# Two block-diagonal spreads of an attention tile moved from ScalarE and TensorE to VectorE copies

## The chip, the core and the metric

The kernel runs on one core of one Trainium2 chip. The engines named are TensorE (PE, its weight loads PEld), VectorE (DVE), ScalarE (ACT), GpSimd (POOL) and SyncE (SP, which issues the DMAs here). The metric is the device time of one execution in microseconds: 1706.17 us is the median of three runs of the kernel before (1702.48, 1706.17, 1710.71).

## The reference, cut to what matters

Four blocks run one after the other on x of shape 4 x 512 x 128, each with a residual and a layer norm: sparse attention, a mixture of 16 experts with 4 chosen per token, a selective scan with 16 states, and a top-1 mixture of 8 experts. The change lies in the attention. A query sees its last 64 positions and 32 more that an index score picks:

```python
_, idx = jax.lax.top_k(I, kk)                       # 96 positions: 64 local, 32 picked
key_c = (c_kv @ W_uk)[bi, idx].reshape(B_, L_, kk, N_HEAD, D_HEAD)
value = (c_kv @ W_uv)[bi, idx].reshape(B_, L_, kk, N_HEAD, D_HEAD)
scores = (jnp.einsum('bhld,bhlkd->bhlk', q_c, k_c) + jnp.einsum('bhld,blkd->bhlk', q_r, key_r)) * scale
attn = jax.nn.softmax(scores.astype(jnp.float32), axis=-1).astype(v.dtype)
out = jnp.einsum('bhlk,bhlkd->bhld', attn, v)
```

The picked keys and values differ from query to query, so their two products are small: 8 heads by 32 picked keys for each query.

## The kernel before, in words

Each of the 4 batch rows is cut into 4 attention tiles of 128 queries, 16 tiles in all. Every engine has a hand-written program in order, cut into phases by `yield`. `rows_loop` runs batch row 0's attention alone; then, for the batch rows 1, 2 and 3, `weave` takes one phase of the attention of row b and one phase of the rest (experts, scan, top-1 experts) of row b-1 in turn, on every engine; at the end the rest of row 3 runs alone. A tile has 14 phases. So within a woven batch row the four tiles lie beside different work: tile 0 beside the experts, tile 1 beside the last experts and the inputs of the scan, tile 2 beside the scan itself, tile 3 beside the end of the scan and the top-1 experts. There is no scheduler: what stands behind a waiting instruction on its engine waits with it.

The steps of a tile that matter, with their names:

- `QA` (queries by head, 128 queries on the partitions) is transposed by VectorE in blocks of 32 into `QT` (L1424, phase 7). `QT` holds 4 groups of 32 queries, one on each group of 32 partitions. `spread_query` on ScalarE (L1010) copies each group into its own 8 columns of 32 in `QBD` (phase 7, 4 copies of 32 partitions x 512). The rest of `QBD` stays zero, so that one matmul handles 4 queries at once.
- In phases 8 to 11 the picked rows are gathered: TensorE spreads the indices (L677), ScalarE copies them out (`ib`, L1018), VectorE compares them (`onehot`, L1433), TensorE multiplies (L692, `pick`), ScalarE copies the result into `G` (L1032), VectorE turns and transposes it into `GT`.
- In phase 12 TensorE multiplies `QBD` with `GT` (L721): the picked scores. In phase 13 VectorE subtracts the maximum (`SRd`, L1472), ScalarE takes the exponent (`PR`, L1036).
- In phase 14 VectorE sums `PR` (L1477). TensorE transposes and spreads `PR` by 32 small matmuls with a slice of the identity into bank 0 (L733), ScalarE copies that in 4 pieces into `PBD` (L1040), TensorE multiplies `PBD` with `G` (L740), ScalarE copies the result into `RO` (L1048), and SyncE sends `RO` through a bounce buffer (L450, L454). The next tile's first matmuls on TensorE (L578) wait for `RO`.

Of the rest these lines are named later: the experts' sigmoid on ScalarE (L1074 to L1078, L1099) with VectorE's L1564, L1570 and L1576 and TensorE's L802 and L805, the scan on VectorE (L1657 scan, L1648 and L1667 products), the row norm's input L1680, and the top-1 experts' TensorE L891 and VectorE L1744.

Of the kernel before, what the change touches and what calls it, by code (L numbers as in the profile page):

```python
# [13 lines left out]
ALU = mybir.AluOpType  # L14
ACT = mybir.ActivationFunctionType
AX = mybir.AxisListType
# [3 lines left out]
NT = L // P  # L20
# [51 lines left out]
def build(nc, x, w128, w64, consts, setup_c, out, at128, at64, atc, ats):  # L72
    with ExitStack() as ctx:
# [6 lines left out]
        def signal(name, per, unit=1, first=0):  # L80
            s = Signal(semaphore(name), per, unit, first)
            signals[name] = s
            return s

        signals = {}
        bank = [ctx.enter_context(nc.psum_tensor(f"bank{n}", [P, 512], F32)) for n in range(8)]
# [30 lines left out]
        ident = co("ident")  # L117
# [38 lines left out]
        PR = sb("PR", [P, 8, 32])  # L156
        PT = sb("PT", [P, 8, 32])
        muq, qr_c, qr_s = SR, SRd, PT
        krot = PR[:, :, :].rearrange("p (s n) c -> p s n c", s=2)
        QA = sb("QA", [P, NH, 2, 32])  # L160
# [3 lines left out]
        QT = sb("QT", [P, NH, 2, NCOL])  # L164
        QBD = sb("QBD", [P, NCOL, 2, 4, NH])
# [8 lines left out]
        PBD = sb("PBD", [P, 8, 4, 4, NH])  # L174
# [120 lines left out]
        qt_ok = signal("query_columns_ready", NT)  # L295
        qbd_ok = signal("query_columns_spread", NT)
        psum_ok = signal("picked_prob_sums_ready", NT)
        pbd_ps = signal("picked_probs_spread_in_psum", NT)
# [127 lines left out]
        def _(sp):  # L426
# [7 lines left out]
            def tiles(b, last=False):  # L434
# [4 lines left out]
                for i in range(NT):  # L439
# [4 lines left out]
                    sp.wait_ge(psum_ok.sem, psum_ok.at(b, i + 1))  # L444
# [66 lines left out]
        def _(pe):  # L511
# [53 lines left out]
            def tiles(b):  # L565

                for i in range(NT):
# [147 lines left out]
                    pe.wait_ge(qbd_ok.sem, qbd_ok.at(b, i + 1))  # L715
# [12 lines left out]
                    pe.wait_ge(pr_ok.sem, pr_ok.at(b, i + 1))  # L728
                    pe.sem_inc(hold_pe, 1)
                    of_bb = ident.rearrange("p (a b h) -> p b a h", a=4, b=4)  # L730
                    for xx in range(8):
                        for bb in range(4):
                            m = mm(bank[0][32 * bb:32 * bb + 32, 256 + 32 * xx:288 + 32 * xx], PR[:, xx, :], of_bb[:, bb, :, :],  # L733
                                   start=True, stop=True, skip_group_check=True)
                    m.then_inc(pbd_ps.sem, pbd_ps.up())
# [177 lines left out]
        def _(act):  # L913
# [27 lines left out]
            def tiles(b):  # L941

                for i in range(NT):
# [61 lines left out]
                    def spread_query():  # L1005
                        act.wait_ge(qt_ok.sem, qt_ok.at(b, i + 1))
                        if i >= 1:
                            act.wait_ge(sr_ps.sem, sr_ps.at(b, i))
                        for bb in range(4):
                            m = A(QBD[32 * bb:32 * bb + 32, :, :, bb, :].rearrange("p t k h -> p k t h"),  # L1010
                                  QT[32 * bb:32 * bb + 32, :, :, :].rearrange("p h k t -> p k t h"), ACT.Copy)
                        m.then_inc(qbd_ok.sem, qbd_ok.up())

# [9 lines left out]
                    spread_query()  # L1023
# [14 lines left out]
                    act.wait_ge(pbd_ps.sem, pbd_ps.at(b, i + 1))  # L1038
                    for bb in range(4):
                        m = A(PBD[32 * bb:32 * bb + 32, :, :, bb, :],  # L1040
                              bank[0][32 * bb:32 * bb + 32, 256:512].rearrange("p (x a h) -> p x a h", x=8, a=4), ACT.Copy)
                    m.then_inc(pbd_ok.sem, pbd_ok.up())
# [211 lines left out]
        def _(dve):  # L1254
# [79 lines left out]
            def tiles(b):  # L1334
# [12 lines left out]
                for i in range(NT):  # L1347
# [74 lines left out]
                    if i >= 1:  # L1422
                        dve.wait_ge(qbd_ok.sem, qbd_ok.at(b, i))
                    dve.transpose(QT[:, :, :, :], QA[:, :, :, :]).then_inc(qt_ok.sem, qt_ok.up())  # L1424
# [52 lines left out]
                    dve.tensor_reduce(RO[:, :, 33], PR[:, :, :], AX.X, ALU.add).then_inc(psum_ok.sem, psum_ok.up())  # L1477
# [331 lines left out]
PER = {"vec": 121, "vec2": 70, "vec_k": 6, "act": 8, "act2": 33, "act_k": 2}  # L1809
# [92 lines left out]
```

## Time and profile before

| | value |
|---|---|
| median of 3 runs | 1706.17 us |
| the profiled execution's own time | 1706.17 us |
| its span, first to last instruction | 1704.3 us |
| TensorE busy | 975.1 us, 57% |
| VectorE busy | 1121.1 us, 66% |
| ScalarE busy | 649.0 us, 38% |
| GpSimd busy | 120.6 us, 7% |
| granted TensorE clock, mean | 0.722 of full speed |

The profile's page gives for each engine its busy time, then the groups of equal instructions with their busy time, the mean of one and the idle time of their engine just before them. The busy shares are averages over stages: batch row 0's attention alone ends shortly before 300 us, the three woven batch rows follow at a distance of some 400 us, and the rest of row 3 alone begins at about 1470 us. A time in a timeline row is counted from the start of the span.

### The profile page before, as it was taken

The numbers are of one execution on the slowest core, as the hardware profiler recorded it, in microseconds if no ns is written. First come the engines' busy times: TensorE is split into PE (matmuls) and PEld (weight loads), VectorE is DVE, ScalarE is ACT, GpSimd is POOL, SyncE is SP. The second block draws the span as 40 slices with busy tenths as digits, with TensorE's granted clock in tenths as the row PEclk, the third lists the DMA queues.
The fourth block names the chain that finished last, engine by engine and source line by source line (L and its number), as shares of the span: only waits on it lengthen the run. The fifth ranks groups of instructions, "written<-read, shape, count | busy, mean of one in ns | idle before, by whom it ended". The sixth has DMA issues, their size and how long they took to land. (4 is left out here: it accounts for less than half of the span.)

```text
span 1704.3 us, 30971 instructions
## 1 busy us (share of the span) xinstructions
PE 975.1 (57%) x11296; PEld 609.3 (36%) x11296; DVE 1121.1 (66%) x2695; ACT 649.0 (38%) x1338; POOL 120.6 (7%) x168
## 2 busy tenths in 40 slices
PE   3565564566446566466547567466646667363454
PEld 2444452344224243243324235244424335131112
DVE  4345562466699974555689876446769986434995
ACT  2443442545443331354634331254735322244220
POOL 0000000021001000021101000002100100020000
PEclk8556775777668787677757777678957877675686
DMA  3000000200212100200022200020012200111220
GB/s 118 1 8 8 8 2 14 51 8 2 59 39 71 48 2 8 49 17 8 5 66 76 70 1 3 12 51 8 2 58 63 80 15 2 36 28 51 74 74 6
DMA packets 48745, 55.44 MB, mean 33 GB/s; under 512 B 21200, under 2 KB 27344, under 8 KB 48400
## 3 DMA queue, kind: packets, MB, share of 16 engines
q1 hardware_dynamic: 48592, 53.42, 12.4%
q8 instruction: 93, 1.52, 0.4%
q14 instruction: 60, 0.49, 0.1%
HBM read 49.73 MB, written 3.67 MB: 31 GB/s over the span
## 5 line engine op out<-in xcount | busy, mean ns | idle before, releaser
L692 PE MATMUL bank<-tparts,onehot 128*128 128x64 bf16 x3840 | 165.5, 211 | 76.9 <-DVE onehot L1433 76.7
L692 PEld LDWEIGHTS bank<-tparts,onehot 128*128 128x128 bf16 x3840 | 155.8, 110 | 100.8 <-issue 56.2
L1657 DVE TENSOR_TENSOR_SCAN SG<-big 128x512 f32<-128x512 f32 x128 | 150.2, 1215 | 6.8 <-DVE GT L1449 2.1
L1433 DVE TENSOR_SCALAR onehot<-ib,CO 128x512 bf16<-128x512 f16 x320 | 106.1, 394 | 69.1 <-ACT ib L1018 61.8
L1018 ACT ACTIVATE ib<-bank 128x512 f16<-128x512 f32 x128 | 75.5, 596 | 131.8 <-PE bank L677 131.4
L847 PE MATMUL bank<-XP,CO 128*128 128x512 f32 x128 | 84.0, 791 | 60.5 <-DVE XP L1667 60.2
L847 PE MATMUL bank<-CV,CO 128*128 128x512 f32 x128 | 89.2, 835 | 50.0 <-DVE CV L1667 50.0
L974 ACT ACTIVATE relu_s<-bank,nml 128x192 f32<-128x192 f32 (+1 forms) x128 | 52.9, 425 | 159.8 <-DVE nml L1396 159.8
L1148 ACT ACTIVATE big<-DEL,Aneg 128x512 f32<-128x512 f32 x128 | 84.7, 716 | 66.3 <-DVE SG L1657 55.4
L1219 POOL TENSOR_TENSOR g_s<-G,trig 128x128 f32<-128x128 f32 x64 | 41.1, 642 | 907.4 <-ACT G L1032 907.4
L515 PE MATMUL bank<-CO,relu_s 128*128 128x128 f32 (+2 forms) x256 | 46.5, 343 | 68.5 <-ACT relu_s L974 68.5
L802 PE MATMUL bank<-XRT,W 128*128 128x512 f32 (+1 forms) x72 | 55.6, 864 | 48.3 <-DVE SG L1570 47.7
L1648 DVE TENSOR_TENSOR big<-DU,BC 128x1024 f32<-128x1024 f32 x64 | 78.1, 1220 | 0.4
L1010 ACT ACTIVATE QBD<-QT 32x512 f32<-32x512 f32 x64 | 69.8, 1090 | 6.6 <-DVE QT L1424 6.0
L721 PE MATMUL bank<-GT,QBD 128*32 128x32 f32 x2048 | 31.2, 238 | 69.7 <-DVE GT L1449 69.7
L1391 DVE TENSOR_REDUCE ml<-bank 128x2 f32<-128x384 f32 (+1 forms) x64 | 33.7, 568 | 50.3 <-PE bank L612 32.6
L1564 DVE SCALAR_TENSOR_TENSOR SG<-bank,SG 128x512 f32<-128x512 f32 (+1 forms) x32 | 22.1, 690 | 67.2 <-ACT SG L1078 65.5
L515 PEld LDWEIGHTS bank<-CO,relu_s 128*128 128x128 f32 (+2 forms) x256 | 36.3, 162 | 78.4 <-issue 76.9
L847 PEld LDWEIGHTS bank<-XP,CO 128*128 128x128 f32 x128 | 28.1, 241 | 100.4 <-DVE XP L1667 51.6
L677 PE MATMUL bank<-ident_h,idxh 128*128 128x128 f16 x512 | 60.2, 252 | 5.4 <-ACT PLT L991 5.4
L847 PEld LDWEIGHTS bank<-CV,CO 128*128 128x128 f32 x128 | 29.1, 252 | 89.1 <-DVE CV L1667 65.3
L1242 POOL TENSOR_TENSOR HT<-SG,big 128x512 f32<-128x512 f32 x28 | 36.1, 1290 | 334.2 <-DVE SG L1576 202.3
(307 smaller groups left out, 2149.1 us busy)
## 6 DMA issues: line engine op xcount, KB each, us to landing
BC<-bc_rows SPq DMA_DIRECT2D x128, 256.0 KB, 4.4
big<-comb_rows SPq DMA_DIRECT2D x8, 1024.0 KB, 9.9
rows_bounce<-RO SPq DMA_DIRECT2D x256, 8.5 KB
W<-w SPq DMA_DIRECT2D x1, 2818.0 KB, 15.3
RB<-rows_bounce SPq DMA_DIRECT2D x16, 136.0 KB, 2.1
X<-x SPq DMA_DIRECT2D x4, 256.0 KB, 2.8
out<-CV SPq DMA_DIRECT2D x4, 256.0 KB, 2.3
big<-w SPq DMA_DIRECT2D x1, 576.0 KB, 8.0
```

The lines of the kernel that those rows point to most:

```text
L515: return pe.transpose(o, i_, ident[0:k, 0:k])
L677: m = mm(bank[r % 2][:, q * P:(q + 1) * P], idxh[:, t:t + 1].to_broadcast([P, P]), ident_h[:, :], start=True, stop=True)
L692: m = mm(bank[2 + c % 2][:, (4 * (r % 2) + q) * 64:(4 * (r % 2) + q + 1) * 64], onehot[:, r % 2, kt, q * P:(q + 1) * P], tparts[:, kt, par ...
L802: mm(bank[k0][0:rows, :], wg, XRT[:, :], start=True, stop=True).then_inc(ga_ps.sem, ga_ps.up())
L847: mm(bank[5 + j][:, :], ident, hC[(n - 1) % 2][:, j, :], start=(n == 1), stop=(n == DS)).then_inc(ysum.sem, ysum.up())
L974: m = A(PL[:, hh, c0:224], sc, ACT.Exp, scale=SCALE, bias=nml[:, h:h + 1], accum_out=ll[:, h:h + 1])
L1010: m = A(QBD[32 * bb:32 * bb + 32, :, :, bb, :].rearrange("p t k h -> p k t h"), QT[32 * bb:32 * bb + 32, :, :, :].rearrange("p h k t -> p ...
L1018: A(ib[:, r % 2, :], bank[r % 2][:, :], ACT.Copy).then_inc(ib_sb.sem, ib_sb.up())
L1148: A(dA[:, n % 2, j, :], DEL[:, j, :], ACT.Exp, scale=Aneg[:, j, n:n + 1]).then_inc(dA_ok.sem, dA_ok.up())
L1433: m = TS(onehot[:, r % 2, kt, :], ib[:, r % 2, :], co("pos")[:, kt:kt + 1], None, ALU.is_equal)
L1648: TT(dBu[:, n % 2, :, :], DU[:, :, :], BC[:, n % ROWS_AHEAD, 0:1, :].to_broadcast([P, 2, L]), ALU.mult).then_inc(dBu_ok.sem, dBu_ok.up())
L1657: m = dve.tensor_tensor_scan(hs[:, j, :], dA[:, n % 2, j, :], dBu[:, n % 2, j, :], 0.0, ALU.mult, ALU.add)
```

## The change

The query spread moves from ScalarE to VectorE: after the transpose into `QT` VectorE waits for it and makes the same four copies of 32 partitions x 512. The probability spread loses its 32 matmuls (two passes each) and the four ScalarE copies; VectorE transposes `PR` into `PT` in blocks of 32 and makes sixteen copies of 32 partitions x 64 into `PBD`. Each goes from one group of 32 partitions (`a`) to another (`bb`). Four signals go away, with the waits of TensorE, ScalarE, VectorE and SyncE on them.

```diff
@@ sync @@
-                    sp.wait_ge(psum_ok.sem, psum_ok.at(b, i + 1))
                     sp.wait_ge(ro_sb.sem, ro_sb.at(b, i + 1))
@@ tensor @@
                     pe.wait_ge(gt_ok.sem, gt_ok.at(b, i + 1))
-                    pe.wait_ge(qbd_ok.sem, qbd_ok.at(b, i + 1))
...
-                    pe.wait_ge(pr_ok.sem, pr_ok.at(b, i + 1))
-                    pe.sem_inc(hold_pe, 1)
-                    of_bb = ident.rearrange("p (a b h) -> p b a h", a=4, b=4)
-                    for xx in range(8):
-                        for bb in range(4):
-                            m = mm(bank[0][32 * bb:32 * bb + 32, 256 + 32 * xx:288 + 32 * xx], PR[:, xx, :], of_bb[:, bb, :, :],
-                                   start=True, stop=True, skip_group_check=True)
-                    m.then_inc(pbd_ps.sem, pbd_ps.up())
                     pe.wait_ge(pbd_ok.sem, pbd_ok.at(b, i + 1))
@@ scalar @@
-                    def spread_query():
-                        act.wait_ge(qt_ok.sem, qt_ok.at(b, i + 1))
-                        if i >= 1:
-                            act.wait_ge(sr_ps.sem, sr_ps.at(b, i))
-                        for bb in range(4):
-                            m = A(QBD[32 * bb:32 * bb + 32, :, :, bb, :].rearrange("p t k h -> p k t h"),
-                                  QT[32 * bb:32 * bb + 32, :, :, :].rearrange("p h k t -> p k t h"), ACT.Copy)
-                        m.then_inc(qbd_ok.sem, qbd_ok.up())
...
                     spread(0)
                     spread(1)
                     local_out_t(1)
-                    spread_query()
                     yield
...
-                    act.wait_ge(pbd_ps.sem, pbd_ps.at(b, i + 1))
-                    for bb in range(4):
-                        m = A(PBD[32 * bb:32 * bb + 32, :, :, bb, :],
-                              bank[0][32 * bb:32 * bb + 32, 256:512].rearrange("p (x a h) -> p x a h", x=8, a=4), ACT.Copy)
-                    m.then_inc(pbd_ok.sem, pbd_ok.up())
@@ vector @@
-                    if i >= 1:
-                        dve.wait_ge(qbd_ok.sem, qbd_ok.at(b, i))
-                    dve.transpose(QT[:, :, :, :], QA[:, :, :, :]).then_inc(qt_ok.sem, qt_ok.up())
+                    dve.transpose(QT[:, :, :, :], QA[:, :, :, :]).then_inc(vec.sem, vec.up())
+                    dve.wait_ge(vec.sem, vec.now(b))
+                    for bb in range(4):
+                        m = CP(QBD[32 * bb:32 * bb + 32, :, :, bb, :].rearrange("p t k h -> p k h t"),
+                               QT[32 * bb:32 * bb + 32, :, :, :].rearrange("p h k t -> p k h t"))
...
                     dve.wait_ge(pr_ok.sem, pr_ok.at(b, i + 1))
-                    dve.tensor_reduce(RO[:, :, 33], PR[:, :, :], AX.X, ALU.add).then_inc(psum_ok.sem, psum_ok.up())
+                    dve.tensor_reduce(RO[:, :, 33], PR[:, :, :], AX.X, ALU.add)
+                    dve.transpose(PT[:, :, :], PR[:, :, :]).then_inc(vec.sem, vec.up())
+                    dve.wait_ge(vec.sem, vec.now(b))
+                    for a in range(4):
+                        for bb in range(4):
+                            m = CP(PBD[32 * bb:32 * bb + 32, :, a, bb, :], PT[32 * a:32 * a + 32, :, 8 * bb:8 * bb + 8])
+                    m.then_inc(pbd_ok.sem, pbd_ok.up())
```

In the instructions' order the line numbers of the changed program are smaller, since lines were taken out above them; a row "ISA" is a wait or an increment. VectorE beside the experts, tile 0 of a woven batch row, before (L1424 makes `QT`, L1570 and L1576 belong to the experts):

```order
L1564 SCALAR_TENSOR_TENSOR SG<-bank,SG 128x512
L1566 ISA
L1424 STREAM_TRANSPOSE QT<-QA 128x512
L1569 ISA
L1570 TENSOR_TENSOR SG<-SG,bank 128x512
```

And in the changed program:

```order
L1543 SCALAR_TENSOR_TENSOR SG<-bank,SG 128x512
L1545 ISA
L1393 STREAM_TRANSPOSE QT<-QA 128x512
L1394 ISA
L1396 COPY QBD<-QT 32x2x8x32 x4
L1548 ISA
L1549 TENSOR_TENSOR SG<-SG,bank 128x512
```

The four copies stand between the transpose and the experts' product. VectorE beside the scan, at the end of tile 2 of a woven batch row, before (L1667 and L1657 belong to the scan):

```order
L1667 TENSOR_TENSOR CV<-SG,BC 128x1024
L1668 ISA
L1476 ISA
L1477 TENSOR_REDUCE RO<-PR 128x8
L1654 ISA
L1655 ISA
L1657 SCALAR_TENSOR_TENSOR SG<-big 128x512 x2
```

And in the changed program:

```order
L1646 TENSOR_TENSOR CV<-SG,BC 128x1024
L1647 ISA
L1449 ISA
L1450 TENSOR_REDUCE RO<-PR 128x8
L1451 STREAM_TRANSPOSE PT<-PR 128x256
L1452 ISA
L1455 COPY PBD<-PT 32x8x8 x16
L1633 ISA
L1634 ISA
L1636 SCALAR_TENSOR_TENSOR SG<-big 128x512 x2
```

The transpose and the sixteen copies stand between the sum of the probabilities and the next step of the scan. TensorE at the end of tile 3 of a woven batch row, before (L891 belongs to the top-1 experts):

```order
L891 MATMUL bank<-W,XRT 128x512
L728 ISA
L733 MATMUL bank<-CO,PR 32x32 x32
L736 ISA
L740 MATMUL bank<-G,PBD 32x32 x32
L890 ISA
L891 MATMUL bank<-W,XRT 128x512
```

And in the changed program:

```order
L877 MATMUL bank<-W,XRT 128x512
L722 ISA
L726 MATMUL bank<-G,PBD 32x32 x32
L876 ISA
L877 MATMUL bank<-W,XRT 128x512
```

The spreading matmuls are gone; the matmuls on `PBD` still stand ahead of the top-1 experts' next product.

## Rows read from the trace of the kernel before

**Rows 1.** Busy time by stage: start:end, us, PE, PEld, DVE, ACT, POOL (instructions), PEclk, DMA, GB/s

```profile
500.00:600.00 100.00, 61.64 (x699) 35.28 (x700) 92.37 (x146) 36.58 (x69) 7.93 (x8) 0.77 0.25 62
```

**Rows 2.** Groups of ScalarE: line, operation, xcount | busy us, mean ns | idle before

```profile
L1010 ACT ACTIVATE QBD<-QT 32x512 f32<-32x512 f32 x64 | 69.8, 1090 | 6.6 <-DVE QT L1424 6.0
...
L1018 ACT ACTIVATE ib<-bank 128x512 f16<-128x512 f32 x128 | 75.5, 596 | 131.8 <-PE bank L677 131.4
...
L1040 ACT ACTIVATE PBD<-bank 32x256 f32<-32x256 f32 x64 | 23.9, 373 | 11.8 <-PE bank L733 11.2
```

**Rows 3.** Timeline, batch row 0, tile 0: start us, us, instruction [idle before]

```profile
62.02 0.35 DVE L1433 TENSOR_SCALAR onehot<-ib,CO 128x512 bf16<-128x512 f16 x1 [5.75 <-ACT ib L1018]
...
63.59 4.31 ACT L1010 ACTIVATE QBD<-QT 32x512 f32<-32x512 f32 x4
...
64.75 0.61 PE L677 MATMUL bank<-ident_h,idxh 128*128 128x128 f16 x4
...
67.93 1.09 ACT L1018 ACTIVATE ib<-bank 128x512 f16<-128x512 f32 x2
68.56 0.84 DVE L1433 TENSOR_SCALAR onehot<-ib,CO 128x512 bf16<-128x512 f16 x2 [4.63 <-ACT ib L1018]
```

**Rows 4.** Timeline, batch row 0, end of tile 0

```profile
83.96 0.42 ACT L1036 ACTIVATE PR<-SRd 128x256 f32<-128x256 f32 x1 [6.37 <-DVE SRd L1472]
84.48 0.42 DVE L1477 TENSOR_REDUCE RO<-PR 128x8 f32<-128x256 f32 x1 [0.55 <-ACT PR L1036]
...
87.34 1.08 PE L740 MATMUL bank<-G,PBD 128*32 128x32 f32 x64 [1.73 <-ACT PBD L1040]
```

**Rows 5.** Timeline, beside the experts (batch row 1, tile 0)

```profile
332.96 0.69 DVE L1570 TENSOR_TENSOR SG<-SG,bank 128x512 f32<-128x512 f32 x1 [1.88 <-ACT SG L1099]
...
334.94 1.12 PE L802 MATMUL bank<-XRT,W 128*128 128x512 f32 x2
...
338.97 0.60 ACT L1074 ACTIVATE SG<-bank 128x512 f32<-128x512 f32 x1
...
365.97 0.42 DVE L1477 TENSOR_REDUCE RO<-PR 128x8 f32<-128x256 f32 x1
...
369.81 0.75 PE L740 MATMUL bank<-G,PBD 128*32 128x32 f32 x64 [2.06 <-ACT PBD L1040]
```

**Rows 6.** Timeline, beside the scan's inputs (batch row 1, tile 1)

```profile
408.35 0.68 DVE L1570 TENSOR_TENSOR SG<-SG,bank 64x512 f32<-64x512 f32 x1 [1.73 <-ACT SG L1099]
...
442.64 0.41 DVE L1477 TENSOR_REDUCE RO<-PR 128x8 f32<-128x256 f32 x1
443.55 1.08 PE L740 MATMUL bank<-G,PBD 128*32 128x32 f32 x64 [1.72 <-ACT PBD L1040]
```

**Rows 7.** Timeline, beside the scan (batch row 1, tile 2)

```profile
505.37 2.30 DVE L1657 TENSOR_TENSOR_SCAN SG<-big 128x512 f32<-128x512 f32 x2
...
556.45 0.42 DVE L1477 TENSOR_REDUCE RO<-PR 128x8 f32<-128x256 f32 x1
...
556.79 2.33 DVE L1657 TENSOR_TENSOR_SCAN SG<-big 128x512 f32<-128x512 f32 x2
```

**Rows 8.** Timeline, beside the top-1 experts (batch row 1, tile 3)

```profile
613.54 0.69 DVE L1680 TENSOR_TENSOR Y<-bank,XR 128x512 f32<-128x512 f32 x1 [1.29 <-PE bank L854]
...
658.01 0.75 PE L740 MATMUL bank<-G,PBD 128*32 128x32 f32 x64 [1.72 <-ACT PBD L1040]
658.39 0.42 DVE L1477 TENSOR_REDUCE RO<-PR 128x8 f32<-128x256 f32 x1
...
659.86 3.16 DVE L1744 SCALAR_TENSOR_TENSOR Y<-bank,gate,Y 128x128 f32<-128x128 f32 x8 [1.04 <-PE bank L891]
```

**Rows 9.** Timeline, small VectorE instructions of the set-up and of the keys

```profile
12.96 0.28 DVE L1767 COPY WQ<-big 64x256 f32<-64x256 f32 x1
...
28.96 0.63 DVE L1277 TENSOR_TENSOR PR<-table,trig 128x64 f32<-128x64 f32 x4
29.63 0.22 DVE L1282 TENSOR_TENSOR QB<-PR 128x64 f32<-128x64 f32 x1
```

More of the change, by code:

```diff
@@ L294, in build @@
         pr_ok = signal("picked_probs_ready", NT)
[L295 to L298, printed above, removed]
         pbd_ok = signal("picked_probs_spread", NT)
@@ L1806, in build @@
             assert s.k == s.per, f"{name} rises {s.k} times in a batch row, not {s.per}"
-PER = {"vec": 121, "vec2": 70, "vec_k": 6, "act": 8, "act2": 33, "act_k": 2}
+PER = {"vec": 129, "vec2": 70, "vec_k": 6, "act": 8, "act2": 33, "act_k": 2}
 SET_SIN = 5
```

## The prediction, made before the run

> **What bounds the kernel now.** I read the busy time by stage first, then the groups of ScalarE, then the timeline at both edited places in each of the 16 tiles. The busy table shows that no engine is full over the whole span, but beside the scan VectorE is busy for 92 of 100 us [rows 1]; what is added to it there is added to the time. Elsewhere tiles run on chains: an engine sits idle until another hands over. The groups show what ScalarE gives up: 64 query copies of 1090 ns and 64 probability copies of 373 ns, 5.9 us per tile, 94 us in all [rows 2]. That is an engine with room, so the timelines must say how much of it anybody waits for. They also give the slack of VectorE at the place of the new copies: it waits 5.75 us in batch row 0 [rows 3], 1.88 us beside the experts [rows 5], 1.73 us in tile 1 [rows 6], nothing beside the scan, where the scan starts at once [rows 7], and 1.29 us in tile 3 [rows 8].
>
> **The two unknown prices.** Call q the time of the four query copies on VectorE, c that of the sixteen probability copies. No row of before shows either.
>
> For q, a VectorE instruction of 512 elements takes 0.69 us [rows 5], and I add 0.03 for the step to the next: 4 x 0.72 = 2.9 us. Below: a copy of 256 elements takes 0.28 and an instruction of 64 takes 0.22 [rows 9], so 192 elements more cost 0.06 and 512 would take about 0.36, q = 1.5. Above: ScalarE's 1.09 for the same tensor with its long steps [rows 2], q = 4.4. I take 2.9, the row of the same engine and size.
>
> For c, 64 elements take 0.22 us alone, and four such in a row 0.63, that is 0.16 each, since they overlap [rows 9]. Do the sixteen overlap? Each writes another group of 32 partitions than the one ahead of it. ScalarE's rows bear on that: two full-width copies in a row take 1.09 where one takes 0.596, an overlap of 0.1; but its four query copies, each on another group, take 4.31, four times 1.08, with none [rows 2, 3]. So I take 16 x 0.22 = 3.5 us. Below: 16 x 0.16 = 2.5. Above: the 0.28 of the small copy [rows 9], 16 x 0.28 = 4.5. The Trainium skill, VectorE: DVE Perf Modes, section "Two Vector instructions with no wait between them", says that an instruction which starts its input or output in another quadrant than the last one starts only after all earlier ones have finished; by that rule c is the 3.5, without it the 2.5, and ScalarE's rows agree with it in kind.
>
> **The query spread, tile by tile.** Four tiles alone (batch row 0): the copies lie under VectorE's 5.75 us of waiting, cost nothing, and would cost their 2.9 if that cover were gone. The gain: TensorE's index spread ends at 65.36 and its ScalarE copy starts at 67.93, behind the query copies [rows 3]: 2.5 us late. The second spread and the copy of `G` are next late, which leaves 1.9. In tiles 1 to 3 the picks are two, three and four times as long and take up the wait: I count 0.9, 0.8 and 0.6. Sum -4.2.
>
> Three tiles beside the experts: the copies pass the 1.88 of slack [rows 5] by 1.0, so L1570, L802 behind it and all after them are 1.0 later. In return ScalarE's L1074, which starts at 338.97 behind the query copies though L802 is done at 336.06, can start at 337.1: -1.9 each [rows 5], -5.7.
>
> Three tiles 1: slack 1.73 [rows 6], so VectorE is 1.15 late; ScalarE is free earlier. These nearly cancel, I count +0.4 each: +1.2.
>
> Three tiles beside the scan: no slack, +2.9 each, +8.7. Three tiles 3: slack 1.29 [rows 8], +1.6 each, +4.8. ScalarE's relief is worth nothing in these six, since VectorE or the picks come last.
>
> Sum of the query spread: -4.2 - 5.7 + 1.2 + 8.7 + 4.8 = +4.8.
>
> **The probability spread, tile by tile.** The new path from the start of the sum L1477 to the start of L740 is 0.34 for the sum, 0.42 for a transpose of 256 elements (as the sum of 256 takes [rows 4]), 0.04 for the wait behind it (as from L1277 to L1282 [rows 9]), 0.10 for the hand-over to TensorE (as from `PR` to the sum [rows 4]), and c: 0.90 + c = 4.4 us. Behind L740 stand `RO` and with it the next tile's first matmuls, and whatever TensorE and ScalarE have queued from the rest.
>
> Alone: L1477 starts at 84.48, L740 at 87.34, 2.86 later [rows 4]. New 4.4: +1.5 each, +6.0. Beside the experts: 365.97 to 369.81, 3.84, because the ScalarE copies stood behind the experts' sigmoid [rows 5]; +0.5 each, +1.5. Tile 1: L1477 starts only 0.91 before L740 [rows 6], because the old path did not need VectorE; +3.5 each, +10.5. Beside the scan VectorE itself is the path: today the scan follows the sum by 0.34 [rows 7], now transpose, hand-over and copies come between: +0.46 + c = +4.0 each, +12. Tile 3: L740 starts 0.38 before the sum [rows 8], VectorE being busy with L1744; the new start is 4.7 to 4.8 later, and TensorE's L891, for which L1744 waits 1.04 already [rows 8], is queued behind it: +4.7 each, +14.1.
>
> Sum of the probability spread: 6.0 + 1.5 + 10.5 + 12 + 14.1 = +44.1. The removed matmuls and the removed SyncE wait give nothing of their own: the matmuls are the first part of the old path, which is replaced whole, and SyncE waits for `RO`, which comes later.
>
> **The sum.** +4.8 + 44.1 = +49, against the profiled execution's own 1706.2 (span 1704.3 and 1.9 around it), which is also the median: 1755 us.
>
> **Rivals.**
> 1. The copies overlap, c = 2.5: every tile is 1.0 cheaper, 16 us: 1739. For it: VectorE's own four in 0.63 [rows 9]. Against: those stay on the same partitions.
> 2. The query copies are slow because of their steps: each element goes 256 bytes beyond the last. q = 4.4, +1.5 in the 12 woven tiles, +18: 1773. For it: ScalarE's 1090 against 596 ns for as many elements [rows 2]. The Trainium skill, Advanced Engine Details and Errata, "Memory Cachelines", has accesses that leave a 16-byte line pay a penalty; the ScalarE rows agree.
> 3. The query copies run at the small copy's rate, q = 1.5: -1.0 and -0.4 in tiles 0 and 1, -1.4 and -1.4 in tiles 2 and 3, three times: -13: 1742.
> 4. Hidden: outside the scan the idle third of VectorE takes everything in. Left are 3 x (2.9 + 4.0) = 20.7 beside the scan, less the gains 4.2 and 5.7: 1717; with both lower prices the scan's part is 3 x 4.5 = 13.5: 1710. Against: the waits of tiles 1 and 3 stand in a row with `RO`.
> 5. Faster: ScalarE is what the 13 tiles outside the scan wait for, and its whole 5.9 us come off in each, 76 us, instead of the net 3.9 counted above for the query spread of these tiles: 1706 + 49 + 4 - 76 = 1683. It decides once more than 53 of the 76 come back. For it: the 4.63 of waiting behind the query copies [rows 3]. Against: of that 4.63 at most 2.5 are ScalarE's, by the end of the spread matmul.
>
> **How the numbers follow.** Chances: forecast 0.39 (own range 1745 to 1765: 0.4 on c in 16 tiles and 0.3 on q in 12, 6 and 4 us either way), rival 1 0.20, rival 2 0.15, rival 3 0.10, rival 4 0.10, rival 5 0.06. The lower prices together give 1755 - 16 - 13 = 1726, the upper ones 1755 + 18 + 16 = 1789. The range runs from 1722 to 1783: it leaves out rival 5, most of rival 4 and the top. A difference of 0.5% (8.5 us) is about what a measurement of this kernel tells from none. Slower by more: forecast, rivals 1 to 3 and half of rival 4, 0.89. Within: 0.05, the other half. Faster: 0.06.
>
> **What would show it.** In the profile after: the sixteen copies in a tile take 3.5 us from first to last (2.5: rival 1), the four 2.9 (4.4 or 1.5: rivals 2, 3). Beside the scan each tile is 6.9 us longer and VectorE busier. In tiles 1 and 3 L740 (then L726) starts 3.5 and 4.7 later, its idle time put down to VectorE's `PBD`. In batch row 0 the wait before the second pair of comparisons shrinks from 4.63 to about 2. The prediction is wrong in its core if those waits of tiles 1 and 3 are there and the batch rows are no longer than before.

## The result, and the profile after

The changed kernel takes 1751.64 us (median of 4 runs, 1744.23 to 1755.93), the kernel before 1705.82 us beside it: a ratio of 1.0262, with a 95% interval of 1.0241 to 1.0284. The forecast was 1755. The profiled execution of the changed kernel has a span of 1750.8 us, 46.5 us more than before.

The groups of the changed kernel (line, operation, xcount | busy us, mean ns | idle before):

```profile
L1396 DVE COPY QBD<-QT 32x512 f32<-32x512 f32 x64 | 38.6, 602 | 1.2
L1455 DVE COPY PBD<-PT 32x64 f32<-32x64 f32 x256 | 48.8, 191 | 3.9
L726 PE MATMUL bank<-G,PBD 128*32 128x32 f32 x1024 | 16.7, 236 | 99.8 <-DVE PBD L1455 99.8
```

The same product in the kernel before:

```profile
L740 PE MATMUL bank<-G,PBD 128*32 128x32 f32 x1024 | 14.5, 217 | 28.8 <-ACT PBD L1040 28.6 <-issue 0.2
```

VectorE took over 64 and 256 copies, 87 us of work, for the 94 us that ScalarE gave up [rows 2]. TensorE stood idle 99.8 us ahead of the second product, all of it put down to `PBD`; before it was 28.8, and 12.5 ahead of the removed matmuls.

The timeline of the changed kernel (start us, us, instruction, idle before), in places that answer to rows 3 and 5 to 8: the query copies in batch row 0 and beside the experts, the probability copies there, the end of tile 1, the end of tile 2 beside the scan, and the end of tile 3.

```profile
57.13 2.43 DVE L1396 COPY QBD<-QT 32x512 f32<-32x512 f32 x4
62.84 0.35 DVE L1406 TENSOR_SCALAR onehot<-ib,CO 128x512 bf16<-128x512 f16 x1 [3.29 <-ACT ib L995]
...
66.85 0.35 DVE L1406 TENSOR_SCALAR onehot<-ib,CO 128x512 bf16<-128x512 f16 x1 [2.10 <-PE bank L687]
...
67.92 0.35 DVE L1406 TENSOR_SCALAR onehot<-ib,CO 128x512 bf16<-128x512 f16 x1 [0.71 <-ACT ib L995]
...
332.57 2.48 DVE L1396 COPY QBD<-QT 32x512 f32<-32x512 f32 x4
335.06 0.69 DVE L1549 TENSOR_TENSOR SG<-SG,bank 128x512 f32<-128x512 f32 x1
336.52 0.30 PE L510 MATMUL bank<-CO,OLT 128*128 128x128 f32 x1 [0.95 <-ACT OLT L968]
336.68 1.12 PE L788 MATMUL bank<-XRT,W 128*128 128x512 f32 x2
337.83 0.60 ACT L1045 ACTIVATE SG<-bank 128x512 f32<-128x512 f32 x1 [1.45 <-PE bank L788]
...
364.64 1.27 POOL L1213 TENSOR_TENSOR HT<-SG,big 128x512 f32<-128x512 f32 x1 [6.87 <-DVE SG L1555]
365.31 3.64 DVE L1455 COPY PBD<-PT 32x64 f32<-32x64 f32 x16
...
444.71 0.41 DVE L1450 TENSOR_REDUCE RO<-PR 128x8 f32<-128x256 f32 x1
445.50 3.17 DVE L1455 COPY PBD<-PT 32x64 f32<-32x64 f32 x16
448.83 1.08 PE L726 MATMUL bank<-G,PBD 128*32 128x32 f32 x64 [7.71 <-DVE PBD L1455]
...
564.19 0.42 DVE L1450 TENSOR_REDUCE RO<-PR 128x8 f32<-128x256 f32 x1
565.00 3.18 DVE L1455 COPY PBD<-PT 32x64 f32<-32x64 f32 x16
568.21 2.34 DVE L1636 TENSOR_TENSOR_SCAN SG<-big 128x512 f32<-128x512 f32 x2
568.33 1.08 PE L726 MATMUL bank<-G,PBD 128*32 128x32 f32 x64 [8.21 <-DVE PBD L1455]
...
674.00 0.42 DVE L1450 TENSOR_REDUCE RO<-PR 128x8 f32<-128x256 f32 x1
678.12 1.08 PE L726 MATMUL bank<-G,PBD 128*32 128x32 f32 x64 [7.25 <-DVE PBD L1455]
```

The four query copies take 2.45 us, the sixteen probability copies 3.18 us. Beside the experts they take 3.64 (3.54 in the last batch row), and the first copy alone makes the difference: it takes 0.65 us instead of 0.18 and ends 0.05 us behind GpSimd's product (`POOL`, L1213), which began ahead of it; the other fifteen are as long as elsewhere. From the sum to L726 it is now 4.12 us in every tile outside the experts; it was 2.86 alone, 0.91 in tile 1 and -0.38 in tile 3 [rows 4, 6, 8]. The scan, which followed the sum by 0.34 us [rows 7], now follows by 4.02.

To see where the 46.5 us arise I cut both traces at three starts in each of the 16 tiles: the transpose into `QT`, the sum of `PR`, and the second product (L740, now L726). In the table "Q" is the growth from the transpose to the sum, "P" from the sum to the product, each summed over the tiles of one kind; "between" is the growth from a product to the next tile's transpose, over the whole program, with its start and end. The first line is the prediction's sum, the others are differences of traces; the kernels below the second line are those of the experiments.

| kernel | Q alone | experts | tile 1 | scan | tile 3 | P alone | experts | tile 1 | scan | tile 3 | between | total |
|---|---|---|---|---|---|---|---|---|---|---|---|---|
| forecast | -4.2 | -5.7 | +1.2 | +8.7 | +4.8 | +6.0 | +1.5 | +10.5 | +12 | +14.1 | 0 | +49 |
| changed | -4.9 | -12.1 | +3.5 | +7.7 | +1.8 | +5.0 | +1.8 | +9.6 | +14.6 | +13.2 | +6.4 | +46.5 |
| query only | -3.7 | -10.5 | +1.7 | +8.4 | +5.6 | -0.4 | +1.5 | 0.0 | -2.9 | 0.0 | +5.9 | +5.7 |
| probability only | -1.0 | +0.2 | +0.5 | +0.3 | +3.9 | +5.0 | +1.8 | +9.6 | +14.6 | +13.2 | +8.3 | +56.3 |
| query, tile 0 only | -3.6 | -11.7 | +1.8 | +0.2 | +3.9 | -0.1 | -0.1 | +0.1 | -1.1 | 0.0 | +6.1 | -4.4 |
| the same, filled | +0.4 | -11.5 | +2.1 | +0.3 | -1.8 | +0.1 | -0.1 | -0.1 | -1.1 | 0.0 | +11.3 | -0.4 |
| probability, filled | +0.5 | +2.5 | +0.7 | -0.2 | -5.2 | +5.0 | +1.8 | +9.6 | +14.6 | +13.2 | +11.6 | +54.1 |

Each line is one execution. Executions of one kernel lie up to 19 us apart ("the same, filled" ran 12 times, from 1686.75 to 1705.66, and the slowest is the profiled one; "query only" was profiled 3 us above its median), so of the other columns a few us say nothing by themselves. The P part is the same to 0.1 us in three kernels, +44.2: it is the loss. The Q part gains 12 us beside the experts and gives 13 back in the tiles behind. The 6.4 between is in no term of the forecast; the kernels with the query spread alone have about as much.

### The profile page after: what moved, and what is told of

Its sections match the earlier page's. It is cut to its first block and busy times, and to the rows that moved or that the text cites. A ratio compares the mean times of both kernels' runs of the same rounds, so it can differ in the third digit from the quotient of the medians.

```text
span 1750.8 us, 29056 instructions
## 1 busy us (share of the span) xinstructions
PE 967.0 (55%) x10272; PEld 600.1 (34%) x10272; DVE 1214.8 (69%) x3031; ACT 556.0 (32%) x1210; POOL 118.9 (7%) x168
## 3 DMA queue, kind: packets, MB, share of 16 engines
q1 hardware_dynamic: 48592, 53.42, 12.1%
## 5 line engine op out<-in xcount | busy, mean ns | idle before, releaser
L510 PE MATMUL bank<-CO,relu_s 128*128 128x128 f32 (+2 forms) x256 | 47.0, 346 | 68.4 <-ACT relu_s L960 68.4
L788 PE MATMUL bank<-XRT,W 128*128 128x512 f32 (+1 forms) x72 | 55.7, 866 | 49.9 <-DVE SG L1549 49.2
L726 PE MATMUL bank<-G,PBD 128*32 128x32 f32 x1024 | 16.7, 236 | 99.8 <-DVE PBD L1455 99.8
L510 PEld LDWEIGHTS bank<-CO,relu_s 128*128 128x128 f32 (+2 forms) x256 | 36.5, 163 | 78.3 <-issue 76.7
L1723 DVE SCALAR_TENSOR_TENSOR Y<-bank,gate,Y 128x128 f32<-128x128 f32 x128 | 44.9, 351 | 21.2 <-PE bank L877 16.2
L1213 POOL TENSOR_TENSOR HT<-SG,big 128x512 f32<-128x512 f32 x28 | 36.2, 1292 | 342.9 <-DVE SG L1555 207.7
```

The source lines that it names most:

```text
L510: return pe.transpose(o, i_, ident[0:k, 0:k])
L788: mm(bank[k0][0:rows, :], wg, XRT[:, :], start=True, stop=True).then_inc(ga_ps.sem, ga_ps.up())
L1723: STT(out=Y2[:, i, :], in0=bank[5 + k][:, e * P:(e + 1) * P], scalar=gate[:, i, 4 * k + e:4 * k + e + 1], in1=Y2[:, i, :], op0=ALU.mult, o ...
```

## The experiments

**Each half alone.** The first kernel has only the ScalarE calls removed and the four copies on VectorE, the second only the probability spread.

```diff
-                    spread_query()
+                        m = CP(QBD[32 * bb:32 * bb + 32, :, :, bb, :]..., QT[32 * bb:32 * bb + 32, :, :, :]...)
```

> The kernel before with the query spread alone moved to VectorE. Theory (the prediction's sum with the four copies at the 2.45 us that the profile after shows instead of 2.9): -4.2 in batch row 0, -5.7 beside the experts, nothing in the tiles 1, +7.4 beside the scan, +3.5 in the tiles 3: +1, so 1707 us, a ratio of 1.000 to 1.002. Rival A (VectorE's time counts in all twelve woven tiles and ScalarE's relief in none): +29, 1.017. Rival B (most of the 46 us of the whole change came by the probability spread and this edit is a gain): -8 or more, at or below 0.995.

> The kernel before with the probability spread alone moved to VectorE. Theory (the prediction's sum with the sixteen copies at the measured 3.2 us instead of 3.5): 44.1 less 16 x 0.3 = +39, 1745 us, 1.023. If the query spread costs as rival A of the other run says, this is +17, 1.010. If both spreads only cost together, because VectorE passes its slack only when both are there, then this is below +30, 1.017, and the two runs' sum falls short of the 46 us of the whole change.

Measured: the query spread alone 1.0007 (0.9991 to 1.0023), no change, as its sum of +1 us said. The probability spread alone 1.0308 (1.0287 to 1.0328): +54 us by the medians where the theory said +39, and more than the whole change. Its P part is the 44.2 of the whole change; the other 12 us lie outside the copied stretches, 3.9 in the tiles 3 and 8.3 between. So the halves do not add up, and not for the reason that I had offered as a rival (slack that only both together pass). The trace of the same stretch of tile 3 in batch row 1 shows one thing that differs. Before, from 617.29 on, and in the probability-only kernel, from 633.57 on:

```profile
617.29 2.74 PE L692 MATMUL bank<-tparts,onehot 128*128 128x64 bf16 x48 [3.79 <-DVE onehot L1433]
...
624.65 1.56 PE L692 MATMUL bank<-tparts,onehot 128*128 128x64 bf16 x48
```

```profile
633.57 2.74 PE L689 MATMUL bank<-tparts,onehot 128*128 128x64 bf16 x48 [3.79 <-DVE onehot L1417]
...
641.97 2.62 PE L689 MATMUL bank<-tparts,onehot 128*128 128x64 bf16 x48
```

Behind the same 3.79 us of idle time the first 48 matmuls take 2.74 us in both; later ones take 1.56 us in one and 2.6 in the other. The granted clock says why. Of the kernel before these are four windows of 2 us in tile 3 of batch row 1 and of batch row 2 (start:end, us, PE, PEld, DVE, ACT, POOL, granted clock, DMA, GB/s), and then the 10 us from 5 us behind the transpose in each of the three woven batch rows:

```profile
617.53:619.53 2.00, 2.00 (x42) 2.00 (x40) 1.70 (x7) 0.00 (x0) 0.00 (x0) 0.50 0.03 8
621.53:623.53 2.00, 0.90 (x16) 0.66 (x12) 1.53 (x7) 1.43 (x3) 0.18 (x1) 1.00 0.00 0
...
1017.65:1019.65 2.00, 2.00 (x42) 2.00 (x40) 1.70 (x7) 0.00 (x0) 0.00 (x0) 0.50 0.04 8
1019.65:1021.65 2.00, 2.00 (x38) 2.00 (x36) 0.22 (x1) 0.60 (x1) 0.00 (x0) 0.50 0.00 0
...
616.53:626.53 10.00, 7.93 (x178) 7.70 (x178) 7.22 (x25) 2.85 (x7) 0.91 (x2) 0.83 0.01 3
1016.65:1026.65 10.00, 7.94 (x135) 7.71 (x136) 6.20 (x22) 2.86 (x7) 0.92 (x2) 0.67 0.01 3
1408.48:1418.48 10.00, 8.21 (x185) 7.97 (x186) 7.31 (x25) 3.04 (x8) 0.92 (x2) 0.83 0.01 2
```

TensorE is at its lower level (0.50, 1.2 GHz) behind the idle time in both; in batch row 1 it is back at the full 2.4 GHz one pick sooner than in batch row 2. The probability-only kernel has the late return twice:

```profile
632.81:642.81 10.00, 7.94 (x135) 7.71 (x136) 6.33 (x23) 2.84 (x7) 0.91 (x2) 0.67 0.01 2
1055.98:1065.98 10.00, 7.94 (x135) 7.70 (x136) 6.29 (x23) 2.85 (x7) 0.91 (x2) 0.67 0.01 2
1460.83:1470.83 10.00, 8.21 (x179) 7.97 (x180) 7.31 (x25) 2.89 (x8) 0.92 (x2) 0.83 0.01 2
```

Before, the stretch from `QT` to the sum takes 46.9 us at 0.83 and 49.7 at 0.67, with the same work in it; the probability-only kernel has 50.1 and 50.5. Some of the 6.4 between goes with the clock too. In batch row 2 the stretch ahead of tile 2 grew by 1.8 us in the changed kernel, and all of that arises at four matmuls of the scan's inputs. They took 1.87 us before, at a granted clock of 1.00, and 3.75 after, at 0.50:

```profile
857.02 1.87 PE L837 MATMUL bank<-XD,W 8*128 8x512 f32 x4 [2.44 <-ACT XD L1130]
```

```profile
879.20 3.75 PE L823 MATMUL bank<-XD,W 8*128 8x512 f32 x4 [2.22 <-ACT XD L1101]
```

**The slope of the copies.** The changed kernel with its sixteen copies made twice:

```diff
+                    m.then_inc(vec.sem, vec.up())
+                    dve.wait_ge(vec.sem, vec.now(b))
+                    for a in range(4):
+                        for bb in range(4):
+                            m = CP(PBD[32 * bb:32 * bb + 32, :, a, bb, :], PT[32 * a:32 * a + 32, :, 8 * bb:8 * bb + 8])
```

> The changed kernel with the sixteen probability copies made twice, a wait between them: 3.25 us more on VectorE per tile. Theory (these copies stand on the path in all 16 tiles): +52 us on the changed kernel, 1804 us, 1.057 of before. Rival (only the scan's tiles and tiles 3 pay, the others have idle time that takes it): 6 x 3.25 = +20, 1771, 1.038.

Measured: 1.0576 (1.0547 to 1.0605), 52 us above the changed kernel by the traces (1803.1 against 1750.8), and 51.3 of them are the P part, 3.2 in each of the 16 tiles. Every microsecond of these copies counts in every tile, in batch row 0 as beside the scan. That settles what an idle third of VectorE is worth here: nothing, since the copies stand where TensorE, `RO` and the next tile wait.

**Does a change of partition group keep copies apart?** Each copy of the changed kernel is written back to the group that it reads, so four in a row stay on one; the move between groups is left out:

```diff
-                            m = CP(PBD[32 * bb:32 * bb + 32, :, a, bb, :], PT[32 * a:32 * a + 32, :, 8 * bb:8 * bb + 8])
+                            m = CP(PBD[32 * a:32 * a + 32, :, bb, a, :], PT[32 * a:32 * a + 32, :, 8 * bb:8 * bb + 8])
```

> The changed kernel with each probability copy written back to the partitions it is read from, so that four copies in a row stay on one group of 32 partitions (the work left out is the move between groups: the attention output is another). Theory (a change of group keeps an instruction from overlapping with the one ahead): the copies take about 0.16 us each inside a group, 2.6 us for sixteen instead of 3.2, and 16 tiles are 0.6 shorter: 1742 us, 1.021 of before. Rival (the 0.2 us is the price of the copy of 64 elements wherever it goes): 3.2 us and 1752, 1.026.

Measured: 1.0113 (1.0091 to 1.0134), 25.8 us less span than the changed kernel. Its group of copies, beside that of the changed kernel shown above:

```profile
L1455 DVE COPY PBD<-PT 32x64 f32<-32x64 f32 x256 | 32.9, 185 | 1.2
```

One copy still takes 185 ns, but 256 of them fill only 32.9 us instead of 48.8. Four in a row, in this kernel and in the changed one:

```profile
82.64 0.49 DVE L1455 COPY PBD<-PT 32x64 f32<-32x64 f32 x4
```

```profile
83.55 0.78 DVE L1455 COPY PBD<-PT 32x64 f32<-32x64 f32 x4
```

Inside a group the copies start 0.10 to 0.11 us apart, each before the last has ended, and 0.19 apart where the group changes; in the changed kernel all start 0.20 apart. The theory stands and was too small: sixteen copies take 2.01 us (2.06 in the mean, with the tiles beside the experts), not 2.6. The 0.16 a copy that it and the prediction used is 0.63 divided by four; the step from start to start in that row is (0.63 - 0.22) / 3 = 0.14. The P part is 18.6 us smaller than in the changed kernel; the other 7 come from elsewhere, 6.8 of them between. By the rule of the Trainium skill that the prediction cited (VectorE: DVE Perf Modes, "Two Vector instructions with no wait between them") an instruction whose input or output starts in another group of 32 partitions is held until the earlier ones have ended; the traces agree, 0.19 and 0.20 against 0.10 us.

**The engine or the sixteen copies?** The kernel before, its 32 matmuls kept, with the four copies from PSUM on VectorE:

```diff
-                    act.wait_ge(pbd_ps.sem, pbd_ps.at(b, i + 1))
-                        m = A(PBD[32 * bb:32 * bb + 32, :, :, bb, :],
...
+                    dve.wait_ge(pbd_ps.sem, pbd_ps.at(b, i + 1))
+                        m = CP(PBD[32 * bb:32 * bb + 32, :, :, bb, :],
```

> The kernel before, its 32 spreading matmuls kept, with the four copies from PSUM into PBD made by VectorE instead of ScalarE: the same way with another engine. It splits the +54 us of the probability spread into the change of engine and the sixteen copies. Theory (both count): VectorE waits about 1.1 us for the matmuls and copies for about 1.3: nothing in batch row 0, +2 in tiles 1, +2.4 beside the scan and in tiles 3, three times: +20, 1728 us, 1.012. Rival A (the sixteen copies are all of it): 1.000. Rival B (all of it is that VectorE has its queue in the path): near the 1.031 of the probability spread alone.

Measured: 1.0159 (1.0127 to 1.0191), which is +27 us; by the medians and by the traces it is +23, where +20 was expected. The trace shows the handicap of the place, beside the scan:

```profile
555.86 0.42 DVE L1472 TENSOR_REDUCE RO<-PR 128x8 f32<-128x256 f32 x1
556.19 1.71 DVE L1475 COPY PBD<-bank 32x256 f32<-32x256 f32 x4
557.93 2.34 DVE L1657 TENSOR_TENSOR_SCAN SG<-big 128x512 f32<-128x512 f32 x2
558.05 1.08 PE L740 MATMUL bank<-G,PBD 128*32 128x32 f32 x64 [4.59 <-DVE PBD L1475]
```

The four copies take 1.71 us on VectorE, hardly more than ScalarE's 1.53, and alone in batch row 0 the path grows by 0.2 us a tile. Its P part is +20: +0.7 alone, -0.6 beside the experts, +3.8, +8.8 and +7.4 in the woven tiles 1 to 3. So nearly half of the loss comes with the engine alone, and most of that is its queue: `PBD` now waits until VectorE gets there, and the scan waits behind it. The other 24 of the 44 are the longer work, transpose and sixteen copies.

**The query spread only where VectorE waits.** Tile 0 of each batch row alone:

```diff
+                    if i < 1:
+                        dve.transpose(QT[:, :, :, :], QA[:, :, :, :]).then_inc(vec.sem, vec.up())
+                        dve.wait_ge(vec.sem, vec.now(b))
...
+                    else:
+                        dve.transpose(QT[:, :, :, :], QA[:, :, :, :]).then_inc(qt_ok.sem, qt_ok.up())
```

> The kernel before, with the query spread on VectorE in tile 0 of each batch row alone; tiles 1 to 3 keep it on ScalarE. Theory (each tile's gain or cost stays where it arises): the trace of the query spread alone shows tile 0 shorter between the transpose into QT and the sum by 2.4 in batch row 0 and by 3.0, 3.5 and 3.9 beside the experts: -12.8, 1695 us, a ratio of 0.9925. Rival (the gain is TensorE's clock by chance and is given back in the next stretches): 0.997 to 1.003.

Measured: 0.9965 (0.9948 to 0.9981), faster than the kernel before, by 6 to 7 us and not by the 12.8 expected. In its trace tile 0 gains 13.5 (1.8 alone, 11.7 beside the experts). Then tile 3 has a clock of 0.67 in all three batch rows and takes 49.7, 49.7 and 47.3 us from `QT` to the sum, 3.9 more than before, and another 6.1 go between. The gain is real, two further kernels with this edit and one more each came out at 0.9964 and 0.9959, and half of it is lost where no instruction was changed.

**The query spread on GpSimd.**

```diff
+                    pool.wait_ge(qt_ok.sem, qt_ok.at(b, i + 1))
+                        m = pool.tensor_tensor(QBD[:, :, :, bb, :]..., QT..., group[:, bb:bb + 1]..., ALU.mult)
```

> The kernel before, with the query spread on GpSimd in all tiles: four full-width products of QT with a column that is 1 on one group of 32 partitions and 0 elsewhere, 4 x 512 elements per partition. ScalarE is relieved of its 4.3 us per tile and VectorE gets nothing. Theory (ScalarE's relief counts in batch row 0 and beside the experts, VectorE's load costs in the others): the gains -2.4, -2.5 and about -3.5 three times, no costs: -14 us, 0.992. Rival (GpSimd's work holds up VectorE's beside it, or GpSimd's own products for the picked rows come late): VectorE's groups get longer and the ratio is at or above 1.000.

Measured: 1.0006 (0.9991 to 1.0022), the rival. The gains of the theory came, 14 us (3.6 in batch row 0, 10.8 beside the experts), and the woven tiles 1 to 3 lost 17: beside the scan the stretch grew by 9.4 us in three tiles, though VectorE got no new instruction. The kernel before, then this one, at the start of tile 2 in batch row 1:

```profile
507.59 1.19 DVE L1648 TENSOR_TENSOR big<-DU,BC 128x1024 f32<-128x1024 f32 x1
508.70 1.21 DVE L1667 TENSOR_TENSOR CV<-SG,BC 128x1024 f32<-128x1024 f32 x1
```

```profile
500.13 3.10 DVE L1658 TENSOR_TENSOR_SCAN SG<-big 128x512 f32<-128x512 f32 x2
500.47 7.58 POOL L1208 TENSOR_TENSOR QBD<-QT,group 128x512 f32<-128x512 f32 x4 [75.81 <-DVE QT L1425]
501.23 2.00 DVE L1658 TENSOR_TENSOR_SCAN SG<-big 128x512 f32<-128x512 f32 x1
503.15 1.99 DVE L1649 TENSOR_TENSOR big<-DU,BC 128x1024 f32<-128x1024 f32 x1
505.07 2.06 DVE L1668 TENSOR_TENSOR CV<-SG,BC 128x1024 f32<-128x1024 f32 x1
```

The two scans took 2.30 us [rows 7] and take 3.10, all of it in the second, which takes 2.00 instead of 1.18; the products take 1.99 and 2.06 instead of 1.19 and 1.21: 2.45 us lost, as much as the copies on VectorE itself. GpSimd's four products are slowed as well, 7.58 us here against 4.07 in tile 0 of batch row 0. The Trainium skill, GPSIMD Engine Reference, "Specifications", has GpSimd's SBUF interfaces shared with VectorE, with contention for instructions that have two SBUF inputs. The products have two, and the trace agrees.

**The clock by itself.** Four kernels put matmuls that nobody reads where TensorE idles: the 32 removed ones back into the changed kernel; 40 small ones ahead of the first picks of tile 3, once with tile 0's query spread and once with the probability spread alone; and 40 ahead of the first picks of every tile.

```diff
+                    if i == 3:
+                        for _ in range(40):
+                            mm(bank[2][:, 0:P], ident_h[:, :], ident_h[:, :], start=True, stop=True)
```

> The changed kernel with the 32 spreading matmuls put back on TensorE ahead of its wait for PBD; nobody reads what they write. Theory (they fit into the 4 us for which TensorE waits in each tile, and cost nothing): 1752 us, 1.026 of before. Rival (TensorE's clock in the stretches behind is what made the two halves of the change not add up, and these matmuls shift it): a difference of 4 us or more either way, with stretches of equal work whose granted clock differs.

> The query spread on VectorE in tile 0 alone, as in the run of that kind, and 40 small matmuls of the identity with itself (nobody reads them) on TensorE ahead of the first picks of tile 3, where TensorE waits 3.8 us for VectorE. In that run the first 10 us behind the copies of tile 3 had a granted clock of 0.67 in all three woven batch rows and the stretch from QT to the sum took 49.7, 49.7 and 47.3 us; in the kernel before it was 0.83 in two of three, at 46.9 and 46.2. Theory (the clock falls because TensorE idles ahead of the picks, and what tile 0 gains is partly lost there by that): the clock there is 0.83 or more in all three, the stretches are 2.8, 2.8 and 1.1 shorter, 1701 - 6.7 = 1694 us, ratio 0.9925. Rival (the picks are slow for another reason and the matmuls only stand in the way): 0.9965 or above.

> The probability spread alone on VectorE, with the same 40 matmuls ahead of the first picks of tile 3. That kernel without them stood at 1.031 where the sum of the parts says 1.023 to 1.026; its tiles 3 had a clock of 0.67, 0.67 and 0.83. Theory (the excess is TensorE's clock): 2 x 2.8 us less, and some 2 us more from the picks at full clock throughout, +54 becomes +46 to +48, ratio 1.0275. Rival (the excess is ScalarE's query copies behind the later end of the tile): 1.031, unchanged.

> As the first of these runs, but the 40 matmuls stand ahead of the first picks of every tile. Theory (they fit into TensorE's wait there): in batch row 0, whose stretches from QT to the sum have a granted clock of 0.65 to 0.77, the picks get faster, 1 us or so per tile, and the ratio is below that of the run with tile 3 alone: 0.990. Rival (beside the experts TensorE does not wait ahead of the first picks, so 2 to 4 us stand in the way of the experts' matmuls three times): 0.995 or above.

Measured: the 32 put back 1.0250 (1.0214 to 1.0286), not to be told from the 1.0262 without them; tile 0's query spread with filled tiles 3 0.9964 (0.9941 to 0.9986), unchanged; the probability spread with filled tiles 3 1.0326 (1.0303 to 1.0349), unchanged; every tile filled 1.0082 (1.0059 to 1.0106), slower. In the last one's trace tile 0 beside the experts has lost 9.9 of its gain of 11.7 and the tiles 1 another 3.7, and batch row 0 stands at +4.1 instead of -3.6: the rival's reading, the matmuls stand in the way. The windows of tile 3 in the third of these kernels, to be read against those of the probability-only kernel above:

```profile
634.30:644.30 10.00, 7.93 (x219) 7.70 (x220) 7.93 (x28) 3.54 (x8) 0.91 (x2) 1.00 0.01 2
1054.09:1064.09 10.00, 7.94 (x219) 7.71 (x220) 7.93 (x28) 3.54 (x8) 0.92 (x2) 1.00 0.01 2
1458.52:1468.52 10.00, 8.20 (x193) 7.96 (x194) 7.73 (x28) 3.44 (x8) 0.92 (x2) 0.88 0.01 3
```

At the place itself the theory holds: the clock is full, x219 matmuls pass where x135 did, and the tiles 3 are 9.1 us shorter (+3.9 became -5.2). But the total fell by 2 us only. The same kernel has 2.3 us more beside the experts, 3.3 more between and 1.5 more in batch row 0, where the 40 matmuls of tile 3 stand on the path (that tile is 2.1 longer than before). So a filled wait buys its stretch, and in these executions other stretches fall the other way. Why the sum comes out near nothing in both kernels with filled tiles 3 is open: that TensorE's clock makes the differences between stretches of equal work is shown, that it makes the +54 of the probability spread alone is not.

**Full-width copies on ScalarE.**

```diff
-                        m = A(PBD[32 * bb:32 * bb + 32, :, :, bb, :], bank[0][32 * bb:32 * bb + 32, 256:512]..., ACT.Copy)
+                        m = A(PBD[:, :, :, bb, :], bank[0][:, 256:512]..., ACT.Copy, scale=group[:, bb:bb + 1])
```

> The query spread on VectorE in tile 0 alone, and the four ScalarE copies from PSUM into PBD made full width: each copies all 128 partitions, scaled by a column that is 1 on its own group of 32 and 0 on the others, so that no copy starts on another group than the one ahead. Theory (the change of group is what keeps copies from overlapping, on ScalarE as on VectorE): the four take 0.39 + 3 x 0.29 = 1.25 us instead of 1.53, which stand on the path to the second product in all 16 tiles: 16 x 0.28 = 4.5 us less than with tile 0's query spread alone, 1696 us, 0.9938. Rival (ScalarE's copies of 256 elements do not overlap wherever they go, 4 x 0.39): 1.55 us and 0.9965, as before this edit.

Measured: 0.9959 (0.9940 to 0.9978), not to be told from 0.9965.

```profile
L1043 ACT ACTIVATE PBD<-bank,group 128x256 f32<-128x256 f32 x64 | 25.0, 473 | 10.6 <-PE bank L735 10.6
83.54 1.57 ACT L1043 ACTIVATE PBD<-bank,group 128x256 f32<-128x256 f32 x4 [1.28 <-PE bank L735]
```

Both sides were half right: the copies now overlap (four of 473 ns in 1.57 us), but one takes 473 ns instead of 373 [rows 2], which eats it. The edit changed two things in a copy, the scale column and the full width, and which of them lengthens it is not shown. The path is as long as before. Its span, 1694.2 against 1699.9, is lower by tile 3, at 0.83, 0.67 and 0.83 (-1.7 us where the other had +3.9), not by the edit.

## Why the prediction came out right, and where its steps missed

- **The place and the size of the loss.** That the P path is on the end in all five kinds of tile holds: alone +5.0 for +6.0, tile 1 +9.6 for +10.5, tile 3 +13.2 for +14.1. These three are the forecast less 0.25 to 0.3 us a tile, the difference between c = 3.5 and the 3.2 measured. Rival 1 (overlap, 2.5) was wrong for this order of copies. That the whole P part meets the forecast to 0.1 (44.2 for 44.1) is luck: these 2.8 less meet 0.3 more beside the experts and 2.6 more beside the scan.
- **Beside the scan** the step missed: +14.6 for +12, though c was smaller. I counted VectorE's own delay (0.46 + c, measured 3.68) and left out that TensorE's product had stood ahead of the sum. In the kernel before it was at 555.88, and the sum at 556.45 [rows 7]:

```profile
555.88 0.75 PE L740 MATMUL bank<-G,PBD 128*32 128x32 f32 x64 [1.72 <-ACT PBD L1040]
```

Now it starts 4.14 behind the sum, so it moved by 4.7 us here, and by 5.8 and 4.1 in the other two batch rows, more than the scan behind it.
- **q was mis-sized**: 2.9 taken, 2.45 measured, inside the bounds. So rival 2 (4.4) falls, and with it the reading of ScalarE's 1090 ns as a hint for VectorE: ScalarE reads in the long steps and writes 8 elements in a row, VectorE the other way round. Whether the steps cost VectorE something is not shown: 602 ns is less than the 690 of an instruction with two inputs, but L1632, with one input and no steps, does 1024 elements in 694. Beside the scan the copies cost 2.4 to 2.6 us a tile, as forecast in kind.
- **Beside the experts** the step failed: forecast -1.9 a tile, measured -2.9, -4.9 and -4.3. I let the experts' first product wait for the late VectorE and everything behind it with it. VectorE was late by only 0.63, and L788 did not wait for it: it stands on TensorE behind L510, which waits for ScalarE's `OLT`. It came 0.27 later, and ScalarE's L1045 started 6.0 us behind the transpose instead of 8.6. ScalarE's relief was worth 2.6 there, more than I gave it. The rest goes with a higher granted clock in these three stretches (0.89, 0.89 and 0.88 where it was 0.86, 0.85 and 0.80); that the clock makes it is not shown.
- **Batch row 0**: -4.9 for -4.2, but otherwise spread: -2.6, -4.3, +0.3, +1.6. The wait before the second pair of comparisons went from 4.63 to 2.10, and 0.71 between the two, as the prediction asked.
- **Tiles 1 and 3 of the query spread**: +3.5 for +1.2, +1.8 for +4.8. The second has -1.8 in one batch row where the clock was 0.67 before and 0.83 after.
- **What no step had**: 6.4 us between the tiles, and ±3 us in single stretches. That the total of +46.5 comes so close to +49 is luck in part: 6.4 us more gain beside the experts than forecast and 6.4 us of loss between that no step had cancel.
- **Rivals 4 and 5** fall by the doubled copies (every microsecond counts) and by the halves (the query spread, ScalarE's relief and VectorE's copies together, comes to +1 us).

## What to carry to other kernels

An engine's idle share says nothing about work that is put between a producer and a waiting consumer: count the new path from hand-over to hand-over, tile kind by tile kind, and check on each queue what the next instruction stands behind. Move a step only in the tiles whose timeline shows the wait: the same edit gave 0.9965 in tile 0 and nothing when made everywhere. Sum small terms with care where TensorE's clock moves, since stretches of equal work differ by 2 to 3 us here.

## What the runs showed of the hardware

- Copies of 64 elements on VectorE start 0.20 us apart when each changes its group of 32 partitions, and 0.10 to 0.11 us apart inside one group. On ScalarE, four copies of 32 partitions x 256, each on another group, fill 1.53 us at 373 ns each, without overlap; four of full width with a scale column fill 1.57 us at 473 ns each, with overlap.
- A VectorE copy of 512 fp32 elements, read in a row and written 256 bytes apart, takes 602 ns; ScalarE took 1090 for the same tensor, read 256 bytes apart and written 8 in a row.
- GpSimd's products slow VectorE's two-input work beside them by some 70% (1.18 to 2.00, 1.19 to 1.99, 1.21 to 2.06 us) and are slowed themselves (four in 7.58 us instead of 4.07): work moved to the idle engine cost VectorE as much as doing it itself. A VectorE copy with one input that begins during a product of GpSimd ended 0.05 us behind it (0.65 us instead of 0.18).
- TensorE's return to 2.4 GHz behind the same idle time comes sooner or later: 48 later matmuls at 1.56 or at 2.6 us. Four others took 1.87 us at a granted clock of 1.00 and 3.75 at 0.50.
